# Two attention layers: rows of the second pass gathered into other memory, and three pieces of VectorE work placed elsewhere

**Trace summary.** How to read it: one execution, slowest core, us unless ns; L and a number is a source line. 1 busy time by engine, 2 the same in 40 slices (tenths; PEclk the granted TensorE clock), 3 DMA queues, 4 the chain that set the end, 5 groups by cost and what they waited for, 6 DMA issues and landing times. The chain is left out here.

```text
span 1105.7 us, 15199 instructions
## 1 busy us (share of the span) xinstructions
PE 597.1 (54%) x3212; PEld 431.2 (39%) x3212; DVE 754.8 (68%) x1798; ACT 416.8 (38%) x945; POOL 439.2 (40%) x549
## 2 busy tenths in 40 slices
PE   0177666676015494288284457156779556048630
PEld 0055444454013343244163245144668344036520
DVE  2668999999955695699897646366635455852658
ACT  0179777776005303004175643041545000437300
POOL 1123635536556077006881027400007776034260
PEclk9988777776555595589697565565889878569755
DMA  6946798895144022000110002100113222000003
GB/s 249 427 185 264 292 356 346 334 355 208 41 100 136 3 74 80 5 1 16 44 33 15 2 16 48 34 1 1 77 79 90 78 79 64 0 5 1 3 1 152
DMA packets 40448, 118.75 MB, mean 107 GB/s; under 512 B 18182, under 2 KB 27916, under 8 KB 35092
## 3 DMA queue, kind: packets, MB, share of 16 engines
q1 hardware_dynamic: 15972, 79.02, 18.4%
q0 software_dynamic: 17888, 30.16, 9.7%
q10 hardware_dynamic: 6480, 8.40, 2.1%
HBM read 107.19 MB, written 15.71 MB: 111 GB/s over the span
## 5 line engine op out<-in xcount | busy, mean ns | idle before, releaser
L1041 POOL DMA_INDIRECT l_rows<-table,l_rec_next x80 | 105.3, 1316 | 92.3 <-PE bank L1338 68.5
L1612 POOL DMA_INDIRECT far_rows<-table,l_rec x64 | 65.4, 1022 | 139.8 <-issue 139.8
L1782 POOL DMA_INDIRECT far_rows<-table,l_rec x40 | 45.5, 1139 | 90.8 <-issue 60.5
L1542 DVE TENSOR_TENSOR acc<-acc,bank 128x264 f32 (+1 forms) x160 | 57.0, 356 | 31.4 <-PE bank L1338 23.1
L1041 POOL DMA_INDIRECT hbuf<-table,l_rec_next x48 | 48.8, 1017 | 52.5 <-PE bank L1338 33.9
L657 POOL DMA_DIRECT2D table<-row x32 | 17.9, 561 | 115.2 <-ACT row L437 64.4
L1689 DVE TENSOR_TENSOR acc<-acc,bank 128x256 f32 x80 | 33.7, 421 | 42.1 <-issue 21.9
L1644 PE MATMUL bank<-far_rows,l_place 128*128 128x256 f32 x128 | 43.2, 509 | 35.1 <-DVE acc L1689 20.5
L1202 ACT ACTIVATE l_back<-bank 128x512 bf16<-128x512 f32 x40 | 24.0, 600 | 91.0 <-PE bank L1245 91.0
L553 PE MATMUL bank<-W0T,row 128*128 128x272 f32 x128 | 50.2, 531 | 7.6 <-ACT row L439 7.6
L838 DVE FIND_INDEX8 J<-vals,adj_rows 128x8 uint32<-128x4096 int32 x12 | 53.0, 4419 | 0.0
(11 more groups left out here) (373 smaller groups left out, 1921.4 us busy)
## 6 DMA issues: line engine op xcount, KB each, us to landing
adj_rows<-in_adj_dram SPq DMA_DIRECT2D x12, 2048.0 KB, 12.3
hbuf<-in_adj_dram SPq DMA_DIRECT2D x8, 2048.0 KB, 10.5
acc<-in_adj_dram SPq DMA_DIRECT2D x8, 2048.0 KB, 12.2
gathered_rows<-in_adj_dram SPq DMA_DIRECT2D x4, 2048.0 KB, 7.8
table<-row POOLq DMA_DIRECT2D x32, 136.0 KB, 6.9
nT<-_L_gnn_neigh_turned_dram ACTq DMA_DIRECT2D x16, 256.0 KB, 12.0
x<-in_x_dram ACTq DMA_DIRECT2D x3, 1024.0 KB, 10.5
table<-far_rows SPq DMA_DIRECT2D x3, 1024.0 KB, 3.8
```

What stands on the lines that cost most here:

```text
L1041: self.nc.gpsimd.indirect_dma_start(self.chunks[c], None, self.table[:, :], bass.IndirectOffsetOnAxis(ap=self.rec[:, c, W_J:W_J + 1].bitca ...
L1542: nc.vector.tensor_tensor(mine, mine, bank_sum[c % 4][:, 0:hw], ALU.add).then_inc(q["merged"], 1)
L1612: nc.gpsimd.indirect_dma_start(G[j][:, u * D:(u + 1) * D], None, table[:, :], bass.IndirectOffsetOnAxis(ap=rec[:, u, W_J:W_J + 1].bitcast( ...
L1782: nc.gpsimd.indirect_dma_start(G[:, c:c + 1], None, table[:, :], bass.IndirectOffsetOnAxis(ap=recs[0][:, c, W_J:W_J + 1].bitcast(U32), axi ...
```

**Starting point.**

- time, median of 3: 1108.64 us (1107.7 to 1112.35)
- profiled execution: 1107.31 us, span 1105.7 us
- busy: PE, DVE, ACT, POOL: 54%, 68%, 38%, 40%
- layer 0, merges of the first pass end / merges of the second pass begin: 414.5 / 475.9 us
- layer 1, merges of the first pass end / merges of the second pass begin: 678.0 / 735.3 us
- layer 0, wait ahead of the second half of the looked-up maxima, pass 1 / pass 2: 1.40 / 1.54 us
- layer 1, last gather of the second pass issued: 707.1 us

**Computes.**

```python
# layer 0: 8 heads of 32
e = leaky_relu(s_dst[:, None, :] + s_src[None, :, :], 0.2); e = where(adj > 0, e, NEG)
h_prime = einsum('ijh,jhd->ihd', softmax(e, axis=1), Wh)
x = x + relu(gamma * (h_prime - mean) * rsqrt(var + EPS) + beta)    # mean, var over the nodes
...
# layer 1: one head, keys of 32 columns and a bias, values of 128
ws = leaky_relu(x_att @ neib_att.T, 0.01); ws = where(adj > 0, ws, NEG)
x = x + concatenate([h @ Wfx + bfx, softmax(ws, axis=1) @ (neigh @ Wv + bv)], axis=1)
```

**Patch.** From the second pass on, chunks are gathered into other homes: in layer 0 into `m.x` (which after layer 0 is loaded again from DRAM) and the first pass's homes, in layer 1 into `gathered_rows` and the start of `l_rows`. For 24 of 40 chunks (`free_sets`) the gather waits for no sum of the pass that runs; the other 16 wait as before, for the first four sets of sums. The records' buffer is given free sooner in the opening pass. In layer 0, half of the fade stands ahead of the use of the looked-up maxima, and the first four weighings between the two halves of the scores. In layer 1, the next pass's one-hots are made one by one between the merges.

```diff
@@ -1037,9 +1037,9 @@
 
-    def chunk(self, c):
+    def chunk(self, c, later=False):
         self.nc.gpsimd.indirect_dma_start(
-            self.chunks[c], None, self.table[:, :],
+            (self.later if later else self.chunks)[c], None, self.table[:, :],
             bass.IndirectOffsetOnAxis(ap=self.rec[:, c, W_J:W_J + 1].bitcast(U32), axis=0),
...
@@ -1173,11 +1173,16 @@
                         pool.sem_inc(m.tick, 1)
-                        for i in range(sets):
-                            pool.wait_ge(q["sum_ready"], it * PASS - PASS + GROUP * (i + 1))
+                        pool.wait_ge(q["homes_free"], it)
+                        pool.sem_inc(m.tick, 1)
+                        for i in free_sets:
+                            for u in range(GROUP):
+                                g.chunk(i * GROUP + u, later=True)
+                        for k, i in enumerate(shared_sets):
+                            pool.wait_ge(q["sum_ready"], it * PASS - PASS + GROUP * (k + 1))
                             pool.sem_inc(m.tick, 1)
                             for u in range(GROUP):
-                                g.chunk(i * GROUP + u)
+                                g.chunk(i * GROUP + u, later=True)
 
...
@@ -1294,6 +1301,7 @@
                         if opening:
+                            pe.sem_inc(q["homes_free"], 1)
                             pe.wait_ge(g.rec_in, 32 if folded else 16)
...
@@ -1301,6 +1309,8 @@
                             scores_turned(0)
+                            if opening:
+                                pe.sem_inc(q["tiles_taken"], 1)
                             last_turned(0)
...
@@ -1315,12 +1325,12 @@
                             turns(9, sets + 1)
+                            if opening:
+                                pe.sem_inc(q["tiles_taken"], 1)
                             for k in (1, 2):
                                 scores_turned(k)
                                 last_turned(k)
                                 tops(k)
-                        if opening:
-                            pe.sem_inc(q["tiles_taken"], 1)
                         pe.wait_ge(q["max_ready"], it + 1)
...
@@ -1339,6 +1349,9 @@
                         pe.sem_inc(q["tiles_taken"], 1)
+                        if not opening:
+                            pe.wait_ge(q["sum_ready"], it * PASS + PASS)
+                            pe.sem_inc(q["homes_free"], 1)
 
...
@@ -1458,6 +1473,27 @@
                                     load_tile(dve, regs, c)
+
+                        def next_place(c):
+                            ins = nc.vector.tensor_tensor(one_hot(place_h, c), m.iota_row_h[:, :], half_words(g.rec)[:, c, H_ROW:H_ROW + 1].broadcast_to([P, P]),
+                                                          ALU.is_equal)
+                            if c % GROUP == GROUP - 1:
+                                ins.then_inc(q["place_ready"], 1)
+
+                        def weigh(c):
+                            if c % half == 0:
+                                dve.wait_ge(q["weight_ready"], it * 2 + (c // half + 1))
+                            mine = rows_of(c, 1)[:, 0, 0:hw].rearrange("p (h d) -> p h d", h=heads)
+                            by = wgt[:, c * heads:(c + 1) * heads].rearrange("p (h o) -> p h o", o=1).broadcast_to([P, heads, width])
+                            nc.vector.tensor_tensor(mine, mine, by, ALU.mult).then_inc(q["scaled_ready"], 1)
+
+                        def fade(k):
+                            each = NT // 4 * heads
+                            mine = acc[:, k * each * width:(k + 1) * each * width].rearrange("p (a d) -> p a d", d=width)
+                            by = change[:, k * each:(k + 1) * each].rearrange("p (a o) -> p a o", o=1).broadcast_to([P, each, width])
+                            s.done(nc.vector.tensor_tensor(mine, mine, by, ALU.mult))
+
+                        ahead = 4
 
...
@@ -1474,8 +1510,9 @@
                                               words[:, :, H_ROW:H_ROW + 1].broadcast_to([P, PASS, heads])).then_inc(q["rows_ready"], 1)
-                        for i in range(early_sets, sets):
-                            place_of(i)
+                        if first or not folded:
+                            for i in range(early_sets, sets):
+                                place_of(i)
                         dve.wait_ge(q["rows_kept"], it + 1)
...
@@ -1505,6 +1542,11 @@
                                 s.done(nc.vector.tensor_tensor(mine, mine, by, ALU.mult))
+                            else:
+                                dve.wait_ge(q["acc_begun"], NT)
+                                dve.wait_ge(q["fade_ready"], it)
+                                fade(0)
+                                fade(1)
                         for h in range(2):
...
@@ -1515,24 +1557,15 @@
                             nc.vector.tensor_scalar(z[:, cols], z[:, cols], 0.0, None, ALU.min).then_inc(q["score_ready"], 1)
+                            if h == 0 and not folded:
+                                for c in range(ahead):
+                                    weigh(c)
                         dve.wait_ge(q["acc_begun"], NT)
-                        if not first:
-                            if not folded:
-                                dve.wait_ge(q["fade_ready"], it)
-                                each = NT // 4 * heads
-                                for k in range(4):
-                                    mine = acc[:, k * each * width:(k + 1) * each * width].rearrange("p (a d) -> p a d", d=width)
-                                    by = change[:, k * each:(k + 1) * each].rearrange("p (a o) -> p a o", o=1).broadcast_to([P, each, width])
-                                    s.done(nc.vector.tensor_tensor(mine, mine, by, ALU.mult))
+                        if not first and not folded:
+                            fade(2)
+                            fade(3)
                         s.wait()
                         s.done(nc.vector.tensor_copy(change, cur))
-
-                        def weigh(c):
-                            if c % half == 0:
-                                dve.wait_ge(q["weight_ready"], it * 2 + (c // half + 1))
-                            mine = rows_of(c, 1)[:, 0, 0:hw].rearrange("p (h d) -> p h d", h=heads)
-                            by = wgt[:, c * heads:(c + 1) * heads].rearrange("p (h o) -> p h o", o=1).broadcast_to([P, heads, width])
-                            nc.vector.tensor_tensor(mine, mine, by, ALU.mult).then_inc(q["scaled_ready"], 1)
 
...
@@ -1541,16 +1574,14 @@
 
-                        ahead = 4
-                        if not folded:
-                            for c in range(ahead):
-                                weigh(c)
                         dve.wait_ge(g.rec_in, it * 16 + 48)
                         dve.sem_inc(m.tick, 1)
                         for c in range(PASS):
                             merge(c)
                             load_tile(dve, regs, c)
-                            if not folded and c + ahead < PASS:
+                            if folded:
+                                next_place(c)
+                            elif c + ahead < PASS:
                                 weigh(c + ahead)
...
@@ -2030,6 +2062,9 @@
                 g.load_first(sp, EARLY, PASS)
+                for k in range(parts):
+                    for first, last, part_rows in some_rows(x, k * each, (k + 1) * each):
+                        sp.dma_start(m.x[:, first * D:last * D].rearrange("p (t d) -> p t d", d=D), part_rows).then_inc(x_in[k], 16)
 
...
@@ -2175,6 +2210,7 @@
                         s.wait()
+                        dve.wait_ge(x_in[k], 16 * len(some_rows(x, k * each, (k + 1) * each)))
                         s.done(nc.vector.scalar_tensor_tensor(part(m.x, k), part(m.hbuf, k), 0.0, part(m.x, k), ALU.max, ALU.add))
...
@@ -2441,12 +2477,18 @@
         m.vec_count = ctx.enter_context(nc.vector.register("vec_count"))
-        rows0 = [(m.hbuf, 0), (m.gathered_rows, 0), (m.hbuf, 16 * ROW0)]
-
-        def rows_of0(c, n):
-            home, at = rows0[gather_group(c)]
-            at += (c - GATHER_GROUPS[gather_group(c)][0]) * ROW0
-            return home[:, at:at + n * ROW0].rearrange("p (c w) -> p c w", w=ROW0)
+        def homes0(places):
+            def rows(c, n):
+                home, at = places[gather_group(c)]
+                at += (c - GATHER_GROUPS[gather_group(c)][0]) * ROW0
+                return home[:, at:at + n * ROW0].rearrange("p (c w) -> p c w", w=ROW0)
+            return rows
+
+        opening_rows0 = homes0([(m.hbuf, 0), (m.gathered_rows, 0), (m.hbuf, 16 * ROW0)])
+        later_rows0 = homes0([(m.x, 0), (m.hbuf, 0), (m.x, 16 * ROW0)])
+
+        def of_chunks(rows):
+            return [rows(c, 1)[:, 0, :] for c in range(PASS)]
 
...
@@ -2479,8 +2521,15 @@
         m.neigh_sum = keep("neigh_sum", [P, D])
-        def rows_of1(c, n):
+        spare1 = 24
+
```

(29 more changed lines are left out.)

**After the run.** New time over old: 0.9743, so faster.

The kernel after the change takes 1081.61 us (median of 4 runs, 1079.78 to 1084.46) against 1108.72 us before (4 runs, 1107.7 to 1112.35): ratio 0.9743, 95% interval 0.9722 to 0.9764. The forecast was 1082 us, range 1074 to 1091 us. The profiled execution took 1084.46 us, the longest of the four (the spans of the other three are 1078.2 to 1080.0 us); its span is 1082.8 us, 22.9 us shorter than the span of the profile before, which came from a short execution (1107.31 us). So the two traces show about 4 us less than the medians, and no trace says where those 4 us lie.

The account below looks back on a forecast made before the run. VectorE's strict order was taken to set the pace where the change acts, waiting for gathers in the second passes. About 17 us from layer 1 and 10 us from layer 0 made 27 us off 1108.6 us: 1082 us, range 1074 to 1091 us.

Parts of the forecast that it names:

- the early start of the gathers of the second passes: Second passes: VectorE waits for gathers; GpSimd idles 67.62 us before layer 1's, and other homes let gathers start early.
- When the gathers can start: Layer 1's second pass: gathers start near 633 us, and the last of 40 is issued near 685 instead of 707.1 us.
- Layer 1, predicted 17 us: Layer 1: waits of 9.78 and 5.40 us and 6.10 us of one-hots go, less 3.5 and 1 us: about 17 us.
- filling the chain of TensorE and ScalarE: Layer 1's second pass, before the first score: TensorE and ScalarE must fill their chain, so some 3.5 us come back.
- the cost of the one-hots between the merges: Layer 1's merges: a one-hot of about 0.2 us should fit 0.34 us of waiting for TensorE; 1 us deducted.
- The prediction's rival: Layer 1: one-hots don't fit, 0.35 us more per 80 merges, 28 us, about 1110 us; chances within 0.5% 0.03, slower 0.02.
- Layer 0, predicted 10 us: Layer 0: gather wait, half fade behind the look-up, weighing between score halves and earlier sums of TensorE gain about 10 us.
- the 2 us that the prediction left for TensorE: Layer 0's second pass: the 6.16 us gather wait goes, but TensorE is ready some 2 us after VectorE; 4 us won.
- Fade and weighing: Layer 0: half the fade fills the 2.72 us look-up wait, worth 2.3 us; weighing gives about 1 us in each pass.
- the merges 1.9 us in both (predicted 1.5): Layer 0: with weighing between the score halves, TensorE's sums start earlier, worth another 1.5 us.
- The load of x was hidden, as predicted: Stage between the layers: loading x again, 4 MB, runs under 35 us of VectorE work and should be hidden.

**Why the prediction came out right, and where its terms were off.**

**The main cause is the early start of the gathers of the second passes.** The prediction said that VectorE, which works in strict order, waits for gathers in the second passes and that other memory lets them start early; that held. In the second pass of both layers of the kernel before VectorE stood waiting for rows that GpSimd had asked for too late: 6.16 us in layer 0, 9.78 and 5.40 us in layer 1. GpSimd issued one gather per 1.30 us and was held until the first pass's sums freed the memory. With other homes and an early start it issues the last gather of layer 1's second pass at 678.2 us instead of 707.1 us, and no wait for a gather is left. With the new homes kept and only the early start taken back, waits of 6.81, 10.35 and 5.34 us for gathers stood in the trace again and the kernel took 1104.8 us (ratio to the kernel before 0.9947); with all of the change 1081.6 us (0.9743). The gathers alone, with all moved VectorE work put back, took 1089.6 us (0.9797, 22.6 us less than the kernel before); the three waits together had been 21.3 us.

**When the gathers can start.** The prediction put the first gather of layer 1's second pass near 633 us and the last near 685 us. They were issued at 627.3 and 678.2 us, and layer 1 itself began 6.5 us earlier than before (596.4 against 602.9 us): right to about 1 us.

**Layer 1, predicted 17 us; 15.1 us in the trace.** The prediction took the two waits and the 6.10 us of one-hots (the matrices of destinations) at the head of the second pass, less 3.5 us for filling the chain of TensorE and ScalarE, less 1 us for the one-hots in their new place. The first three make 17.8 us; from the copy of the records to the end of the scores it was 18.1 us (33.85 to 15.76 us). The term that was off is the cost of the one-hots between the merges: the prediction put about 0.2 us on each and 1 us on all. One took 0.29 us, and merge and one-hot together 0.66 us where a merge alone had 0.62 us; the merges of both passes together grew by 3.3 us. That an operation of 128 columns takes so long could be read before the change: one of 127 columns at 685.02 us took 0.28 us. The last pass makes its one-hots for nobody. With the one-hots put back at the head of the pass the time was 1083.0 us (ratio 0.9748), the same as with them moved (0.9743) within the intervals: 3.3 us less in the merges, 3.3 us more ahead of the scores. So this move gave nothing. The prediction's rival, that the one-hots don't fit in the gaps and eat the gain, had the right place, but the cost was 3.3 us and not 28 us. The size can be read from two rows of the kernel after, with 512 and 128 columns:

```profile
332.06 0.69 DVE L1469 TENSOR_TENSOR l_place_h<-iota_row_h,l_rec 128x512 bf16<-128x512 bf16 x1
...
651.94 0.29 DVE L1478 TENSOR_TENSOR l_place_h<-iota_row_h,l_rec_next 128x128 bf16<-128x128 bf16 x1
```

If the time is a fixed part and one that grows with the columns, these two give an estimate of 0.16 us for the fixed part of each instruction. The Trainium skill states in "VectorE: DVE Perf Modes", section "The TRN2 errata — SBUF-src ops pay a fixed extra latency per instruction", that many small tiles pay a fixed part once for each; the trace agrees, with 1.16 us for four single ones against 0.69 us for the one instruction that makes all four.

**Layer 0, predicted 10 us; 12.7 us in the trace.** The gather wait of 6.16 us became 0.58 us, not the 2 us that the prediction left for TensorE: 5.6 us instead of 4. Another 0.4 us came from a second, short gather wait (0.37 us at 443.89 us before), for the last group of chunks, which the prediction didn't name. Fade and weighing together gave 3.6 us in the second pass (predicted 2.3 and 1) and 1.2 us in the first (predicted 1), the merges 1.9 us in both (predicted 1.5). With this order of work taken back alone the kernel took 1089.0 us (ratio 0.9809), 7.3 us more than with the whole change. With layer 0's gathers taken back alone, and x left in memory, it took 1088.4 us (0.9799), 6.2 us more.

**The load of x was hidden, as predicted, to within 1 us, but the stage it runs in grew.** The stage between the layers took 102.0 us instead of 97.8 us; VectorE waited 8.42 us for TensorE's sums there, 3.68 us before. The rows of VectorE, before and after:

```profile
529.03 0.42 DVE L2150 TENSOR_SCALAR a_mean<-bank 128x256 f32<-128x256 f32 x1 [3.68 <-PE bank L2051]
...
523.07 0.42 DVE L2185 TENSOR_SCALAR a_mean<-bank 128x256 f32<-128x256 f32 x1 [8.42 <-PE bank L2086]
```

The prediction had no term for this. It isn't the load: with layer 0's gathers taken back and x not loaded the stage still took 100.6 us, and with the load and only the order of work in layer 0 taken back 98.5 us. It follows the clock that TensorE was granted in the stage's first 6 us. In seven traces a clock of 1.00 goes with 97.8 and 98.5 us, 0.72 with 99.9 and 100.6 us, 0.50 with 101.8 to 102.0 us. It was 1.00 before the change, 0.50 (1.2 of 2.4 GHz) after it, and the first eight multiplies took 3.75 us instead of 1.97 us. This agrees with the Trainium skill, "TensorE: Matmul & The Clock Gate", section "Part 1: The HAM clock gate (the "warmup" mystery)", that the array runs at either half or full rate; the 0.72 of two other kernels is a mean over 6 us in which the clock stood at 0.50 for a little over 3 us and at 1.00 for most of the rest. After the change the clock was down before the load moved its first bytes. Why it fell just there stays open: before and after the change TensorE was busy for nine tenths of the 28 us ahead, then idle for about 2.15 us at the end of layer 0.

**The sum.** Layer 1 gave 15.1 us instead of 17 (first pass's chain included), layer 0 12.7 us instead of 10, and the stage at the lower clock took back 4.2 us in the profiled execution, which was the slowest of four. The profiled executions before and after are 22.9 us apart and the medians 27.1 us; what makes up the other 4 us stays open, as no other execution has a trace. That the forecast lies 0.4 us from the median rests in part on errors of opposite sign.

**What to carry to other kernels.**

Look at what holds an in-order engine in the later passes of a loop: if it is a transfer whose issue waits only for memory to come free, other memory (here the input itself, which can be loaded again behind later work) can be worth the whole wait, and the issue pace (40 times 1.30 us) tells how early the first must go. Small work moved into the gaps of another loop is priced at the measured time of its small form, with the fixed part of each instruction, against the gap that is really free; splitting ten instructions into forty can cost what it frees, as here. Work put into a wait for another engine (half of a fade behind a look-up) needs no further memory; here it and the weighing put into another wait gave 3.6 us in the second pass, where 3.3 us were forecast.

**What the runs showed of the hardware.**

A gather's issue took 1.50 us where VectorE made one-hots of 512 columns beside it (before, 681 to 686 us) and 1.00 us beside the merges. With the one-hots of 512 columns kept at the head of the pass and the gathers early, three issues beside them took 1.49 to 1.51 us as well (671.67 to 676.78 us). With one-hots of 128 columns between the merges an issue stayed at 0.99 to 1.02 us. In GpSimd's timeline in layer 1, before and after the change:

```profile
680.87 1.50 POOL L1041 DMA_INDIRECT l_rows<-table,l_rec_next  x1 [0.30 <-issue]
682.67 1.50 POOL L1041 DMA_INDIRECT l_rows<-table,l_rec_next  x1 [0.30 <-issue]
684.48 1.50 POOL L1041 DMA_INDIRECT l_rows<-table,l_rec_next  x1 [0.30 <-issue]
686.28 1.00 POOL L1041 DMA_INDIRECT l_rows<-table,l_rec_next  x1 [0.31 <-issue]
```

```profile
648.14 1.02 POOL L1041 DMA_INDIRECT gathered_rows<-table,l_rec_next  x1 [0.30 <-issue]
...
654.74 1.01 POOL L1041 DMA_INDIRECT gathered_rows<-table,l_rec_next  x1 [0.30 <-issue]
...
658.68 1.02 POOL L1041 DMA_INDIRECT l_rows<-table,l_rec_next  x1 [0.30 <-issue]
```

The Trainium skill says in "GPSIMD Engine Reference", section "1. Specifications", that GpSimd shares its SBUF interfaces with VectorE, with contention against VectorE instructions in a two-port mode or with two SBUF inputs. A one-hot reads two inputs from SBUF, a merge one from SBUF and one from a PSUM bank; these rows agree for the long one-hots and show next to nothing of it for the short ones.

The granted clock at the start of the same stage differed from one kernel to the next (1.00, 0.72 or 0.50 over 6 us), with nearly the same TensorE work ahead of it, and the stage of 98 us was up to 4.2 us longer for it.
